# A transformer tail in a new order: the last expert in its own bank, the second tile first, rounding in four steps, one tile's output on ScalarE and GpSimd

**Profile.** How to read it: one execution, slowest core, us unless ns; L and a number is a source line. 1 busy time by engine, 2 the same in 40 slices (tenths; PEclk the granted TensorE clock), 3 DMA queues, 4 the chain that set the end, 5 groups by cost and what they waited for, 6 DMA issues and landing times.

```text
span 56.8 us, 1466 instructions; the slowest of 8 cores (55.9 to 56.8 us)
## 1 busy us (share of the span) xinstructions
PE 49.2 (87%) x546; PEld 34.9 (61%) x546; DVE 39.7 (70%) x128; ACT 28.5 (50%) x65; POOL 24.6 (43%) x54
## 2 busy tenths in 40 slices
PE   4999989788999999799999999999999696896400
PEld 2338959444645676565799999999988533533000
DVE  2836559798985195652695777598876999878850
ACT  0843578581597388634999574428294214100000
POOL 5955820059888895526244800000660063233100
PEclk9999999999999999999999999999999999999965
DMA  0797999993000000000000000000000000000011
GB/s 0 177 250 140 302 261 300 346 341 138 0 12 0 0 0 0 0 12 0 0 12 0 6 6 0 0 12 0 0 6 0 0 0 0 0 0 0 0 46 46
DMA packets 1591, 3.42 MB, mean 60 GB/s; under 512 B 176, under 2 KB 1200, under 8 KB 1328
## 3 DMA queue, kind: packets, MB, share of 16 engines
q1 hardware_dynamic: 1296, 3.05, 19.2%
q10 hardware_dynamic: 288, 0.28, 1.7%
HBM read 3.20 MB, written 0.13 MB: 59 GB/s over the span
## 4 chain that ended last, share of the span: by engine, by line
PE 69%; DVE 19%; issue 3%; ACT 2%; POOL 1%; DVEq 0%; ACTq 0%
PE ps L1032 13%; PE ps L968 9%; PE ps L1080 8%; PE ps L902 5%; PE ps L828 4%; PE ps L899 3%; PE ps L1014 3%; PE ps L936 3%; PE ps L1016 3%; PE ps L1015 3%; PE ps L941 2%; DVE inv_sum L694 2%; DVE kdiag L644 2%; DVE stats L604 2%; DVE k_st L629 2%
## 5 line engine op out<-in xcount | busy, mean ns | idle before, releaser
L353 POOL TENSOR_TENSOR rstd<-var_e,half_neg 128x1 f32<-128x1 f32 (+1 forms) x7 | 4.1, 583 | 16.3 <-DVE var_e L610 16.3
L1080 PE MATMUL ps<-const-float32-0.0 128*128 128x512 bf16 x28 | 8.9, 459 | 0.8 <-PEq L1155 0.8
L1032 PE MATMUL ps<-w_sb,h_sb 128*128 128x128 f32 x64 | 8.4, 279 | 0.0
L536 ACT ACTIVATE probs<-ps 128x512 f32<-128x512 f32 x10 | 5.6, 596 | 5.1 <-PE ps L941 5.1
L1032 PEld LDWEIGHTS ps<-w_sb,h_sb 128*128 128x128 f32 x64 | 7.6, 192 | 0.2 <-issue 0.2
L675 DVE TENSOR_REDUCE neg_max<-ps 128x4 f16<-128x616 f32 x8 | 6.3, 804 | 1.1 <-PE ps L902 1.0
L742 DVE SCALAR_TENSOR_TENSOR acc<-ps,wx,acc 128x128 f32<-128x128 f32 x14 | 4.9, 350 | 1.8 <-PE ps L1032 1.4
L561 ACT ACTIVATE h_sb<-ps 128x512 f32<-128x512 f32 x8 | 4.6, 589 | 2.2 <-PE ps L1016 2.1
L1014 PE MATMUL ps<-xn_hi,w_hi 128*128 128x128 f16 x32 | 5.7, 219 | 0.0
L1016 PE MATMUL ps<-xn_hi,w_lo 128*128 128x128 f16 x32 | 5.7, 219 | 0.0
L1015 PE MATMUL ps<-xn_lo,w_hi 128*128 128x128 f16 x32 | 5.7, 219 | 0.0
(11 more groups left out here) (179 smaller groups left out, 109.3 us busy)
## 6 DMA issues: line engine op xcount, KB each, us to landing
w_sb<-w SPq DMA_DIRECT2D x2, 1024.0 KB, 10.3
rest_sb<-w_rest SPq DMA_DIRECT2D x1, 263.5 KB, 5.7
ctxw_sb<-w_ctx SPq DMA_DIRECT2D x1, 193.0 KB, 5.0
mask_sb<-mask SPq DMA_DIRECT2D x1, 154.0 KB, 3.9
ctx_wk_sb<-ctx_wk ACTq DMA_DIRECT2D x1, 148.5 KB, 3.2
x_sb<-x SPq DMA_DIRECT2D x1, 128.0 KB, 3.0
first_sb<-w_first ACTq DMA_DIRECT2D x1, 128.0 KB, 4.2
out<-x SPq DMA_DIRECT2D x2, 64.0 KB, 1.5
```

Of the source, the lines that this page charges most:

```text
L536: nc.scalar.activation(probs[:, s, u, :], bank(SCB + n % 2), ACT.Exp).then_inc(probs_ready, 1)
L1032: last = nc.tensor.matmul(ps[:, DOWNB[v % 2], D * (e % 2):D * (e % 2) + D], h_sb[:, s, 2 * e + c, :], w2_sb[:, 2 * e + c, :], start=(c == ...
L1080: nc.tensor.matmul(bank(idle), zero.broadcast_to([P, P]), zero.broadcast_to([P, 4 * P]), start=True, stop=True)
```

**Old kernel.**

| what | value |
|---|---|
| timed executions | 58.91 us median (58.87 to 59.05) |
| span of the profiled execution, slowest core | 56.8 us (cores: 55.9 to 56.8) |
| busy PE / VectorE / ScalarE / GpSimd | 87% / 70% / 50% / 43% of the span |
| granted TensorE clock, median of the dies | 0.997 and 0.994 of full speed |
| chain that ended last | TensorE 69%, VectorE 19%, issue 3%, ScalarE 2%, GpSimd 1% |
| last sum on VectorE | 54.46 to 54.81 us; the rest of the span is the store |

**Computes.**

```python
y = jnp.einsum('enh,ehd->end', silu(x_flat @ W1), W2)        # experts
out = jnp.einsum('end,ne->nd', y, combine)
...
K_hat = jnp.cos(jnp.einsum('bsd,dr->bsr', K, Wr) + br)       # second attention
scores = jnp.einsum('bqr,bkr->bqk', Q, K_hat)
probs = jax.nn.softmax(scores, axis=-1)
return jnp.einsum('bqk,bkd->bqd', probs, V)
...
x_q = (x.astype(jnp.float32) / s_in).astype(jnp.float8_e4m3fn)   # x is bfloat16
k_q = (kernel.astype(jnp.float32) / s_k).astype(jnp.float8_e4m3fn)
y = jnp.dot(x_q.astype(jnp.float32), k_q.astype(jnp.float32)) * (s_in * s_k)
y = y.astype(bfloat16) + bias
...
x = x + jnp.tanh(g_xattn[0]) * xattn0(layernorm(x), ctx, mask)
x = x + jnp.tanh(g_ffn[0])   * experts(layernorm(x))
x = x + jnp.tanh(g_xattn[1]) * xattn1(layernorm(x), ctx)
x = x + jnp.tanh(g_ffn[1])   * fp8_product(layernorm(x))
```

**Change tried.** The last expert of tile 1 gets PSUM bank 1, so that expert 6 has a signal of its own. TensorE's list has tile 1's transpose ahead of tile 0's output product, and the last products in a new place among the warming matmuls. Tile 1's probabilities are turned into two banks and copied half by ScalarE, half by VectorE. The constant that rounds is made in one step (exponent mask and half bit, on an input raised by 2^20) and its lower limit is applied inside the two sums, so rounding has four steps; for tile 0 ScalarE makes the two scaled inputs, for tile 1 one of them, from a second transpose in bank 1. Tile 0's output scale goes to ScalarE, its bias to GpSimd. VectorE's list is reordered.

```diff
-                x2_t down:1 s1 up:1:3 down:1:1 down:1:2 down:1:3 p1_t o1 x2_t:1 warm:7:2 s1:1 warm:7:3 xq p1_t:1
-                warm:7:2 o1:1 y1 warm:7:3 warm:7:4 xq:1 warm:7:5 y1:1
+                x2_t down:1 s1 up:1:3 down:1:1 down:1:2 down:1:3 p1_t x2_t:1 o1 s1:1 warm:7:4 p1_t:1 warm:7:1
+                o1:1 xq warm:7:6 xq:1 y1 warm:7:4 y1:1
...
-                norm2 down:1 s1 down:1:1 down:1:2 down:1:3 p1_t norm2:1 o1 norm3 s1:1 xn3 xq p1_t:1 o1:1 norm3:1
-                ys xn3:1 yb xq:1 x4 ys:1 yb:1 x4:1
+                norm2 down:1 s1 down:1:1 down:1:2 down:1:3 norm2:1 p1_t o1 s1:1 norm3 p1_r:1 xn3 p1_t:1 o1:1
+                norm3:1 peak xq xn3:1 peak:1 xq:1 x4 ys:1 yb:1 x4:1
...
                 gate v1 up:0:2 xn1_t:1 up:0:3 up:1 gate:1 up:1:1 x2_t up:1:2 up:1:3 s1 p1_t x2_t:1 s1:1 p1_t:1
+                xu xq xq:1 ys
...
-                w_lo:0:3 norm1:1 norm2 v1 norm2:1 norm3 xq norm3:1 xq:1
+                w_lo:0:3 norm1:1 norm2 v1 norm2:1 norm3 norm3:1 xq xq:1 yb
...
+        LASTB, TAILB = 1, 2
+        def down_place(s, e):
+
+            n = LASTB if s == 1 and e == E_N - 1 else DOWNB[e // 2 % 2]
+            return ps[:, n, D * (e % 2):D * (e % 2) + D]
...
+            def ffn_bias(s, _):
+                pool.wait_ge(y_step[s], 1)
+                nc.gpsimd.tensor_tensor(y_b[:, s, :], y_s[:, s, :], kbias_sb[:, :], ALU.add).then_inc(y_step[s], 1)
...
             def copy_p1(s, _):
                 act.wait_ge(p1_tr[s], 1)
-                nc.scalar.activation(p1_t[0:TH, s, :, :].rearrange("p c q -> p (c q)"),
-                                     ps[0:TH, P1B[s], 0:2 * P], ACT.Copy
+                n = 2 if s == 0 else 1
+                nc.scalar.activation(p1_t[0:TH, s, 0:n, :].rearrange("p c q -> p (c q)"),
+                                     ps[0:TH, P1B[s], 0:n * P], ACT.Copy
                                      ).then_inc(p1_t_ready[s], 1)
+
+            def raised(s, _):
+
+                act.wait_ge(xb_tr[s], 1)
+                act.wait_ge(s_up_set, 1)
+                nc.scalar.activation(fu[:, s, :], bank(L1B[s]).bitcast(BF16)[:, 0:P], ACT.Copy,
+                                     scale=s_up[:, 0:1]).then_inc(fu_set, 1)
+
+            def unquantized(s, _):
+
+                if s == 1:
+                    act.wait_ge(xb_again_tr, 1)
+                nc.scalar.activation(fv[:, s, :], bank(L1B[0] if s == 0 else LASTB).bitcast(BF16)[:, 0:P], ACT.Copy,
+                                     scale=s_inv[:, 0:1]).then_inc(fv_set, 1)
+
+            def unscale(s, _):
+                act.wait_ge(y1_mm[s], 1)
+                act.wait_ge(over_ready[s], 1)
+                nc.scalar.activation(y_s[:, s, :], ps[:, L1B[s], P:2 * P], ACT.Copy, scale=s_row[:, s:s + 1]
+                                     ).then_inc(y_step[s], 1)
...
                     if e >= 1:
                         dve.wait_ge(added[s], e)
+                    if s == 1 and e == E_N - 1:
+                        dve.wait_ge(down_mm[s], v + 2)
...
             def quantize(s, _):
-                dve.wait_ge(xb_tr[s], 1)
-                settled(nc.vector.tensor_scalar(fv[:, s, :], bank(L1B[s]).bitcast(BF16)[:, 0:P], s_inv[:, 0:1],
-                                                None, ALU.mult))
-                round_e4m3(s, xq_t[:, s, :]).then_inc(xq_ready[s], 1)
+
+                if s == 0:
+                    dve.wait_ge(fu_set, 1)
+                else:
+                    dve.wait_ge(xb_tr[s], 1)
+                    settled(nc.vector.tensor_scalar(fu[:, s, :], bank(L1B[s]).bitcast(BF16)[:, 0:P], s_up[:, 0:1],
+                                                    None, ALU.mult))
+                settled(nc.vector.tensor_scalar(fh[:, s, :], fu[:, s, :].bitcast(I32), 0x7F800000, 0x00400000,
+                                                ALU.bitwise_and, ALU.bitwise_or))
+                dve.wait_ge(fv_set, s + 1)
+                least = 1.5 * 2.0 ** 14
+                settled(nc.vector.scalar_tensor_tensor(out=fw[:, s, :], in0=fh[:, s, :].bitcast(F32), scalar=least,
+                                                       in1=fv[:, s, :], op0=ALU.max, op1=ALU.add))
+                nc.vector.scalar_tensor_tensor(out=xq_t[:, s, :], in0=fh[:, s, :].bitcast(F32), scalar=least,
+                                               in1=fw[:, s, :], op0=ALU.max, op1=ALU.subtract
+                                               ).then_inc(xq_ready[s], 1)
+
+            def right_p1(s, _):
+
+                dve.wait_ge(p1_tr[s], 2)
+                nc.vector.tensor_copy(p1_t[0:TH, s, 1, :], ps[0:TH, TAILB, 0:P]).then_inc(p1_right_set, 1)
...
             def turn_xb(s, _):
                 pe.wait_ge(xn_ready[s], 3)
                 nc.tensor.transpose(bank(L1B[s]).bitcast(BF16)[:, 0:P], xb[:, s, :], identb[:, :]
                                     ).then_inc(xb_tr[s], 1)
+                if s == 1:
+                    nc.tensor.transpose(bank(LASTB).bitcast(BF16)[:, 0:P], xb[:, s, :], identb[:, :]
+                                        ).then_inc(xb_again_tr, 1)
```

More of the change, by code:

```diff
@@ L108, in flamingo_half @@
         s_prod = sb("s_prod", [P, 1], F32)
+        s_up = sb("s_up", [P, 1], F32)
         ident16 = sb("ident16", [P, P], F16)
@@ L186, in flamingo_half @@
         fo = sb("fo", [P, P], F32)
+        fu = sb("fu", [P, ST, P], F32)
+        fh = sb("fh", [P, ST, P], I32)
         over = sb("over", [P, P], BF16)
@@ L268, in flamingo_half @@
             "x4_ready peak_set over_ready y_step")
+        p1_right_set, xb_again_tr, fv_set, fu_set, s_up_set = sems("p1_right_set xb_again_tr fv_set fu_set s_up_set")
         def listed(text):
@@ L439, in _ @@
                  "norm0": lambda *_: inverse_deviation(0, 0), "zred": cosine_arguments,
-                 "w_gate": gate_weights, "w_fp8": fp8_weights, "xq": row_scale,
+                 "w_gate": gate_weights, "w_fp8": fp8_weights, "xq": row_scale, "yb": ffn_bias,
                  "norm1": lambda s, _: inverse_deviation(1, s),
@@ L588, in _ @@
                  "khat": cosines, "wqk": query_weights, "xn1_t": copy_xn1, "gate": gate,
-                 "up": silu, "x2_t": copy_x2, "s1": second_probs, "p1_t": copy_p1})
+                 "up": silu, "x2_t": copy_x2, "s1": second_probs, "p1_t": copy_p1,
+                 "xu": raised, "xq": unquantized, "ys": unscale})
         @block.vector
@@ L687, in scales @@
                 dve.wait_ge(rest_in, 16)
-                nc.vector.tensor_tensor(s_prod[:, :], w_r("s")[:, 0:1], w_r("s")[:, 1:2], ALU.mult)
+                nc.vector.scalar_tensor_tensor(out=s_prod[:, :], in0=w_r("s")[:, 0:1], scalar=-1.0,
+                                               in1=w_r("s")[:, 1:2], op0=ALU.mult, op1=ALU.mult)
                 settled(nc.vector.reciprocal(s_inv[:, :], w_r("s")))
+                nc.vector.tensor_scalar(s_up[:, :], s_inv[:, 0:1], 2.0 ** 20, 3.0e38, ALU.mult, ALU.min
+                                        ).then_inc(s_up_set, 1)
             def normalize(s, _):
@@ L741, in add_experts @@
                         dve.wait_ge(added[s], e)
+                    if s == 1 and e == E_N - 1:
+                        dve.wait_ge(down_mm[s], v + 2)
                     nc.vector.scalar_tensor_tensor(
-                        out=acc[:, s, e % 2, :], in0=ps[:, DOWNB[v % 2], D * (e % 2):D * (e % 2) + D],
+                        out=acc[:, s, e % 2, :], in0=down_place(s, e),
                         scalar=wx[:, s, e:e + 1], in1=x1[:, s, :] if e == 0 else acc[:, s, (e + 1) % 2, :],
@@ L784, in scale3, with row_peak @@
                 scale(3, s, x3[:, s, :], xb[:, s, :], rstd[:, 3, s:s + 1])
+            def row_peak(s, _):
                 dve.wait_ge(xn_ready[s], 3)
@@ L819, in _ @@
                  "norm2": norm2, "s1": second_max,
-                 "p1_t": inverse_sums, "o1": o1, "norm3": norm3, "xn3": scale3, "xq": quantize, "ys": unscale, "yb": ffn_bias, "x4": x4_rows})
+                 "p1_t": inverse_sums, "p1_r": right_p1, "o1": o1, "norm3": norm3, "xn3": scale3, "peak": row_peak, "xq": quantize, "ys": unscale, "yb": ffn_bias, "x4": x4_rows})
         @block.tensor
@@ L1031, in down @@
                     for c in range(2):
-                        last = nc.tensor.matmul(ps[:, DOWNB[v % 2], D * (e % 2):D * (e % 2) + D],
-                                                h_sb[:, s, 2 * e + c, :], w2_sb[:, 2 * e + c, :],
-                                                start=(c == 0), stop=(c == 1))
+                        last = nc.tensor.matmul(down_place(s, e), h_sb[:, s, 2 * e + c, :],
+                                                w2_sb[:, 2 * e + c, :], start=(c == 0), stop=(c == 1))
+                    if s == 1 and e == E_N - 2:
+                        last.then_inc(down_mm[s], 1)
                 last.then_inc(down_mm[s], 1)
@@ L1052, in turn_p1 @@
                 pe.wait_ge(p1_ready[s], 1)
-                for c in range(2):
```

(12 more changed lines are left out.)

**Forecast.** The second tile's chain, mostly VectorE, sets the end: 0.73 us earlier, mostly given back; VectorE alone gains 0.3, GpSimd's bias costs up to 0.2. Last sum near 54.35 instead of 54.46, so 58.8 us, range 58.45 to 59.1.

**After the run.** Faster: a run takes 0.81% less time than it did.

| what | before | after |
|---|---|---|
| median of all executions (18 each) | 59.13 us (58.58 to 60.39) | 58.56 us (58.26 to 60.04) |
| ratio to before, 95% interval | | 0.9919 (0.9894 to 0.9945) |
| profiled execution: time, span of the slowest core | span 56.8 us | 58.3 us, span 56.5 us |
| tail: start of the sums of experts 4 and 5 of the second tile to start of the last sum | 11.81 us | 11.31 us |

The kernel became 0.8% faster, about 0.48 us at 59 us. The ratio leaves out executions disturbed in their clock.

A forecast was written before the change was run, and what follows sets the result against it.

The forecast's parts named there:

- the front: Second tile's chain up to its second attention sum: that sum would start at 48.70 instead of 49.43 us, 0.73 us earlier.
- the last expert's own bank: Expert 7 in its own bank: one add left behind the last matmul instead of two, about 0.36 us.
- What is given back ahead of the second tile's last normalization: First tile's peak and rounding ahead on VectorE: normalization starts near 51.05 instead of 51.17, so most of 0.73 us is lost.
- The last part: Second tile's rounding to last sum: about 0.2 us gained; waiting for GpSimd's bias pushes the end back by up to 0.2.
- The way to slower: Warming matmuls between the last products at a lower clock, with GpSimd's sum at 0.7 us: tail 0.3 us later, 59.2 us.

**Why the prediction had the direction and the front right, and the size wrong.**

**The main cause.** The tail is the time from the start of the second tile's sums of experts 4 and 5 to the start of its last sum. The changed kernel is 0.8% faster because the second tile's chain up to its second attention sum (the front of the tail) is 0.72 us shorter, of which 0.22 us is lost again behind it; the tail is 0.50 us shorter, 11.31 instead of 11.81 us, the same to 0.02 us on every core. Putting the first tile's output product back ahead of the second tile's transpose, with everything else kept, made the tail 11.84 us: the whole gain was gone.

**The front, forecast as 0.73 us: right in size.** It measured 0.72: the second tile's scores come about 0.50 us earlier, and the way from there to the second attention sum is about 0.22 us shorter. The forecast worked out 0.36 us of it, for the last expert's own bank; the rest, for the order and the split copy, was one estimate without parts, so that the total came within 0.01 us is partly luck. The parts are not a plain sum. With the last expert back in the old bank 0.31 us was lost, with the copy of the probabilities on ScalarE alone 0.21 us, and with the old order on TensorE 0.53 us although the bank was kept. The bank makes the expert sum ready earlier, and that is of use only where the transpose no longer stands behind a product that waits for ScalarE. The forecast of 0.36 us for the bank was 0.05 us too much.

**What is given back ahead of the second tile's last normalization, forecast as 0.61 us: this step failed.** The forecast had VectorE do the first tile's peak and rounding in 1.34 us (49.71 to 51.05) ahead of that normalization, so that 0.73 us would shrink to 0.12. The block took 0.99 us, 0.26 us were given back, and the normalization came 0.46 us earlier than before. Two things were mis-sized. The two rounding steps that apply a limit and add were priced at 0.35 us, like the other scalar_tensor_tensor rows; they took 0.29. That is 0.12 us. The other 0.23 us is overlap: the first rounding step started 0.19 us after the peak, which lasts 0.28, and the normalization 0.20 us after the last rounding step, which lasts 0.29. The forecast had added full durations and a gap of about 0.03 us for each. That fits the two pairs between them, where each step waits for the one in front: 0.27 us behind a step of 0.23, 0.33 behind one of 0.29. The trace of the kernel before already had a pair without such a wait: this line stands 0.21 us behind the start of the peak at 51.55, which lasts 0.29.

```profile
51.76 0.21 DVE L803 TENSOR_TENSOR y_b<-y_s,kern_all 128x128 bf16<-128x128 bf16 x1
```

The Trainium skill, VectorE: DVE Perf Modes, section Two Vector instructions with no wait between them, says that a held instruction starts only when every earlier VectorE instruction has finished. The traces agree in that the second of each of these three pairs, which waited for nothing, started before the first had ended.

**The shorter rounding carries the result with the front.** With five steps on VectorE for both tiles and the rest of the change kept, peak and rounding of the first tile took 1.63 us, the tail 12.19 us, and the kernel was 1.1% slower than before (ratio 1.0108, 1.003 to 1.0187). In the kernel before, four steps for the second tile alone made the tail 11.55 us, 0.26 us shorter. So the second tile's rounding alone gives about half of the gain in the tail, and the rest of the change without the shorter rounding gives none.

**The last part, forecast as 0.2 us gained and up to 0.2 us lost to GpSimd's bias: the sum came out, the mechanism did not.** From the last normalization to the last sum the tail is 3.25 us against 3.29. In the kernel before with only the second tile's rounding in four steps it is 3.02, so the gain was 0.27 us, and 0.23 us of it were lost. The forecast had the first tile's last sum wait for the bias. The bias took 0.43 us, less than the 0.45 to 0.6 of the forecast, and that sum ended at 53.39 us, before the second tile's last product (53.27 to 53.49) did. The loss was elsewhere: while GpSimd adds the bias, VectorE's last rounding step takes 0.56 us instead of 0.29. With the bias back on VectorE the step took 0.29 us again, and the tail 11.07 us, 0.24 us shorter than the change. That the loss had about the size forecast is luck. The Trainium skill, SBUF — State Buffer, section Who interferes with whom, states that a VectorE instruction with two SBUF inputs contends with a GpSimd instruction that reads SBUF; the runs agree. The section also says that the order of issue decides which of the two blocks. That agrees with one core each in two runs, with the old order on TensorE and with the copy on ScalarE alone: there VectorE's step was 0.01 us ahead and kept 0.29 us, and the bias took 0.57. In neither order was the second held up for the whole length of the first: VectorE's step became 0.27 us longer beside a sum of 0.43, and GpSimd's sum 0.14 us longer beside a step of 0.29.

**The way to slower, warming matmuls ahead of the last product at a lower granted clock: did not occur.** The four warming matmuls between the last products took 1.03 us and ended at 52.53, with a granted clock of 1.00 of full speed from 50.9 to 53.5 us. The second tile's product began at 53.27, released by its rounded input. What a lower clock would have cost was not measured.

**Sum.** Forecast: 0.73 - 0.61 - 0.01 = 0.11 us. Measured: 0.72 - 0.26 + 0.04 = 0.50 us. Of the 0.39 us between, 0.35 us lies in the first tile's peak and rounding.

**What stays open.** With the old order on TensorE the kernel measured 0.5% slower than before (0.1 to 0.85%), while its tail is only 0.03 us longer; where the rest lies was not found. The interval of the four-step rounding alone reaches 1, so its 0.26 us rests on the tail. The new front with VectorE's old order, the first tile's peak and rounding ahead of the second attention sum, was not run, nor was the first tile's scaling back on VectorE, so their shares are not shown.

**What to carry to other kernels.**

A result that is ready earlier is worth nothing while its reader stands in an engine's list behind a step that waits for something else: move the reader together with the producer. When work is moved into a list ahead of a critical step, price it by the distance of starts of like instructions in the trace, not by the sum of their durations. Before work goes to GpSimd, look at what VectorE runs at that moment: here a saved instruction of 0.22 us made VectorE's rounding step 0.27 us longer, on the critical path.

**What the runs showed of the hardware.**

- A VectorE instruction of 128x128 with two SBUF inputs took 0.29 us alone and 0.55 to 0.57 us where GpSimd's 128x128 bfloat16 sum is listed at the same time or up to 0.02 us earlier. It held for tensor_tensor (0.55, rounding in five steps) and for scalar_tensor_tensor (0.56 to 0.57, in four) alike. Where VectorE was 0.01 us ahead, GpSimd's sum went from 0.43 to 0.57 us.
- scalar_tensor_tensor over 128x128 float32 took 0.29 us with constants in the instruction and both inputs in SBUF, as tensor_tensor does (0.29), and 0.34 to 0.35 us in the rows with a scalar per partition. Whether the scalar alone makes the difference was not isolated.
- Two VectorE instructions of 128 columns of which the second waited for nothing started 0.19 to 0.21 us apart where the first is listed with 0.28 or 0.29 us. Where the second waited for the first, they started 0.33 us apart behind one of 0.29 us.
